# Second-layer cross attention: the order of its steps, its PSUM rooms, who copies the transposes, and the shape of the tail matmuls

## The chip, the core and the metric

The program runs on one core of a Trainium2 chip. The metric is device time in microseconds (us) of one execution; three runs of the kernel before took 2288.46, 2289.57 and 2291.0 us, so its median is 2289.57 us. One further execution was recorded by the hardware profiler.

## The reference

Six residual sub-layers run one after the other on x (2 batches x 1024 rows x 256 columns, float32), each followed by a layer norm. The change touches the fifth alone, a gated cross attention of 16 heads over 154 context rows:

```
logits  = einsum(q, k) * 64**-0.5 + bias        # bias: 2 x 16 x 1024 x 154, from memory
weights = where(mask, softmax(logits), 0)       # mask: the same shape
y       = einsum(weights, v)                    # 64 columns a head
gate    = sigmoid(x @ g_weights + g_bias)
x       = layernorm(x + (y * gate) @ o_weights + o_bias)
```

## The kernel before

The rows of x are cut into 16 tiles of 128. In the cross attention each tile g goes through the following named steps; every engine walks one common list of steps (`k.order`) in the same order and does its own part of each, so that list is the queue of each engine, written out by hand. Semaphores join the engines.

- `x.query g,0/1` (L1795, with x1q): two times four projections of 128x128 on TensorE (PE) into one PSUM bank, copied and scaled by ScalarE (ACT, L1877) to `xqT`.
- `x.score g,0/1/2` (L1814): the scores of 6, 6 and 4 heads. The contraction is 64 long, so two heads share the array by rows. VectorE (DVE, L1927) adds the bias and takes the maximum of each head; ACT (L1885) takes the exponential and its sum.
- `x.normal g,0/1`: DVE (L1935, L1936) masks eight heads, GpSimd (POOL, L1974, L1975) divides them by their sums. The first 128 context rows of each head go to `xPm`, the last 26 to `xPt`, four heads to a block of 128.
- `x.turn g,0..4` (L1823): five times four transposes on PE; turns 0 to 3 are those of the heads, turn 4 that of the tails. Each fills a PSUM bank that is copied to `xPT` (L1940), in the kernel before always by DVE.
- `x.gate g,0/1` (L1795, with x1g): projections as for the query; ACT (L1895) takes four tanh of each.
- `x.mix g,0/1`: the weighted sums. Each head's main part (L1849) has 128 rows and 64 columns of weights, so two heads share the array by columns. The tail part (L1838) of a pair of heads uses 64 rows of the array. In the kernel before all 16 main matmuls come first, into two banks, even pairs of heads in one and odd pairs in the other; then come the eight tail matmuls, two of them side by side in the two halves of the rows. DVE multiplies by the gate (L1945).
- `x.out g` (L1858): eight matmuls of 128x256; DVE (L1951) adds the residual (`r`). `stats`, `aggr`, `unit`, `turn 6`, `put`, `f.tile` are the layer norm of the tile and its transposed copy (L157, L161, L182 to L184, L171, L200, L218, L2110).

The steps of neighbouring tiles are interleaved: iteration g of the loop in `cross_order` holds the scores of tile g, the turns, gates and mixes of tile g-1 and the norm of tile g-2. Scores use PSUM banks 0 to 3, `x.out` and the norm share bank 7, and everything else goes through banks 4, 5 and 6. Which of the three a step uses is set by the table `CROSS_BANKS`; `cross_rooms` works out for each step which step used the bank last and so whose reading it has to wait for.

Of the kernel before, what the change touches and what calls it, by code (L numbers as in the profile page):

```python
# [10 lines left out]
ALU = mybir.AluOpType  # L11
# [12 lines left out]
HP = H // 2  # L24
# [36 lines left out]
class Order:  # L61
# [13 lines left out]
    def at(self, *step):  # L75
        return self.number[step]
# [1639 lines left out]


def cross_order(k):


    o = k.order
    o.add(("x.clear",), ("x.fetch", 1), ("x.query", 0, 0), ("x.query", 0, 1))
    for g in range(NT + 1):
        new, old = g < NT, g > 0
        if old:
            o.add(("x.turn", g - 1, 0), ("x.turn", g - 1, 1))
        if new:
            o.add(("x.score", g, 0))
        if old:
            o.add(("x.gate", g - 1, 0), ("x.turn", g - 1, 2), ("x.turn", g - 1, 3))  # L1730
        if new:
            o.add(("x.score", g, 1))
        if g > 1:
            o.add(("unit", 6, g - 2))
        if old:
            o.add(("x.gate", g - 1, 1), ("x.turn", g - 1, 4))
        if new:
            o.add(("x.score", g, 2), ("x.normal", g, 0))
        if g > 1:
            o.add(("turn", 6, g - 2), ("put", 6, g - 2), ("f.tile", g - 2))  # L1740
        if old:
            o.add(("x.mix", g - 1, 0), ("x.mix", g - 1, 1))
        if g + 1 < NT:
            o.add(("x.query", g + 1, 0), ("x.query", g + 1, 1))
        if new:
            o.add(("x.normal", g, 1))
        if old:
            o.add(("x.out", g - 1), ("r", 6, g - 1), ("stats", 6, g - 1), ("aggr", 6, g - 1))
        if g + 2 < NT:
            o.add(("x.fetch", g + 2))  # L1750
    T = NT - 1
    o.add(("unit", 6, T), ("turn", 6, T), ("put", 6, T), ("f.tile", T))
    o.meet()


CROSS_BANKS = {("x.turn", 0): 4, ("x.turn", 1): 5, ("x.gate", 0): 6, ("x.turn", 2): 4, ("x.turn", 3): 5, ("x.gate", 1): 4,
               ("x.turn", 4): 5, ("x.mix", 0): 6, ("x.mix", 1): 5, ("x.query", 0): 4, ("x.query", 1): 6}


def cross_rooms(k):  # L1760


    free, k.xroom = {}, {}
    for step in k.order.steps:
        name = {"x.query": "x.qT", "x.gate": "x.gT", "x.mix": "x.y", "x.turn": "x.pT"}.get(step[0])
        if name:
            bank = CROSS_BANKS[step[0], step[2]]
            k.xroom[step] = (bank, *free.get(bank, (name, 0)))
            free[bank] = (name, k.order.at(*step))


def cross_tensor(e, w, k):
    sem, at, PS = k.sem, k.order.at, k.PS

    def key(m):
        w.wait_ge("load.x1k", 16)
        w.wait_ge("x.kT", m - 1)
        for c in range(DC):
            y = e.matmul(PS[:, 4 + m % 2, 0:B * S2], k.x1w["k"][:, c, m * P:(m + 1) * P], k.ctxT[:, c, :], start=c == 0, stop=c == DC - 1)
        y.then_inc(sem("x.key"), 1)  # L1780

    def value(b, p0):
        n = at("x.value", b, p0)
        w.wait_ge("load.x1v", 16)
        w.wait_ge("value.done", B + n - 1)
        for tail in range(2):
            rw, lo = KT if tail else P, b * S2 + tail * P
            for c in range(DC):
                y = e.matmul(PS[0:rw, 6 + tail, :], k.ctxT[:, c, lo:lo + rw], k.x1w["v"][:, c, p0:p0 + 512], start=c == 0, stop=c == DC - 1)
        y.then_inc(sem("x.value"), 1)  # L1790

    def project(n, g, hf, bank):
        for q in range(4):
            for c in range(DC):
                y = e.matmul(PS[:, bank, q * P:(q + 1) * P], k.x1w[n][:, c, (4 * hf + q) * P:(4 * hf + q + 1) * P], k.XT[:, c, g * P:(g + 1) * P], start=c == 0, stop=c == DC - 1)  # L1795
        return y

    def query(g, hf):
        if g == 0:
            w.wait_ge("load.x1", 16 * 5)  # L1800
            w.wait_ge("value.done", 3 * B)
        bank, name, value = k.xroom["x.query", g, hf]
        w.wait_ge(name, value)
        project("q", g, hf, bank).then_inc(sem("x.query"), 1)

    def score(g, n):
        b = g // BT
        w.wait_ge("x.kT", HP)
        w.wait_ge("x.qT", at("x.query", g, 1))
        for h in range(GROUP * n, min(H, GROUP * (n + 1))):  # L1810
            m, r0 = h // 2, h % 2 * 64
            bank, c = score_place(k, g, n, h)
            w.wait_ge("x.max", score_count(k, g, n, h % 2) - 4)
            y = e.matmul(PS[:, bank, c], k.xqT[r0:r0 + 64, m, :], k.xkT[r0:r0 + 64, m, b * S2:(b + 1) * S2], start=True, stop=True, skip_group_check=True)  # L1814
        y.then_inc(sem("x.score"), 1)

    def turn(g, n):
        bank, name, value = k.xroom["x.turn", g, n]
        w.wait_ge("x.normal", at("x.normal", g, n // 2 if n < 4 else 1))
        w.wait_ge(name, value)  # L1820
        for q in range(4):
            src = k.xPm[:, 4 * n + q, :] if n < 4 else k.xPt[:, 4 * q:4 * q + 4, :].rearrange("p h j -> p (h j)")
            y = e.transpose(PS[:, bank, q * P:(q + 1) * P], src, k.ident[:, :])  # L1823
        y.then_inc(sem("x.turn"), 1)

    def gate(g, hf):
        bank, name, value = k.xroom["x.gate", g, hf]
        w.wait_ge(name, value)
        project("g", g, hf, bank).then_inc(sem("x.gate"), 1)

    def mix(g, tail):

        b = g // BT
        banks = [k.xroom["x.mix", g, n][0] for n in range(2)]
        if tail:
            for m in range(HP):
                r0 = m % 2 * 64
                y = e.matmul(PS[:, banks[m % 2], m // 2 * P:(m // 2 + 1) * P], k.xVt[b][r0:r0 + 64, m, :], k.xPT[r0:r0 + 64, 16 + m // 2, :],  # L1838
                             start=False, stop=True, skip_group_check=True)
                if m >= HP - 2:  # L1840
                    y.then_inc(sem("x.mix"), 1)
            return
        for n in range(2):
            w.wait_ge(*k.xroom["x.mix", g, n][1:])
        w.wait_ge("x.pT", at("x.turn", g, 4))
        for m in range(HP):
            for j in range(2):
                h = m * 2 + j
                e.matmul(PS[j * 64:(j + 1) * 64, banks[m % 2], m // 2 * P:(m // 2 + 1) * P], k.xV[b][:, h * 64:(h + 1) * 64], k.xPT[:, h, :],  # L1849
                         start=m < 2, stop=False, skip_group_check=True)  # L1850

    def out(g):
        w.wait_ge("x.y", at("x.mix", g, 1))
        if g:
            w.wait_ge("ln.r", at("r", 6, g - 1))
            w.wait_ge("ln.put", at("put", 6, g - 1))
        for m in range(HP):
            y = e.matmul(PS[:, 7, D:2 * D], k.xyT[:, m, :], k.x1o[:, m, :], start=m == 0, stop=m == HP - 1)  # L1858
        y.then_inc(sem("x.out"), 1)

    return {"x.key": key, "x.value": value, "x.query": query, "x.score": score, "x.turn": turn, "x.gate": gate, "x.mix": mix, "x.out": out}


def cross_scalar(e, w, k):
    sem, at, PS = k.sem, k.order.at, k.PS
# [31 lines left out]

    return {"x.setup": setup, "x.key": key, "x.query": query, "x.score": score, "x.gate": gate}


def cross_vector(e, w, k):
# [34 lines left out]
        e.tensor_tensor(k.xS[:, h0:h0 + 8, :], k.xS[:, h0:h0 + 8, :], k.xmk[g % 2][:, h0:h0 + 8, :], ALU.mult).then_inc(sem("x.rl"), 1)  # L1936

    def turn(g, n):
        w.wait_ge("x.turn", at("x.turn", g, n))
        e.tensor_copy(k.xPT[:, 4 * n:4 * n + 4, :].rearrange("p n q -> p (n q)"), PS[:, k.xroom["x.turn", g, n][0], :]).then_inc(sem("x.pT"), 1)  # L1940

    def mix(g, odd):
        w.wait_ge("x.mix", at("x.mix", g, odd))
        w.wait_ge("x.gT", at("x.gate", g, 1))
        e.scalar_tensor_tensor(k.xyT[:, odd:HP:2, :], k.xgT[:, odd:HP:2, :], 1.0, PS[:, k.xroom["x.mix", g, odd][0], :].rearrange("p (m q) -> p m q", m=4),  # L1945
                               ALU.add, ALU.mult).then_inc(sem("x.y"), 1)
# [472 lines left out]
```

## Time and profile before

| what | before |
|---|---|
| median of 3 runs | 2289.57 us |
| the profiled execution | 2288.46 us |
| its span, from first to last instruction | 2286.7 us |
| PE busy over the span | 1815.0 us, 79% |
| DVE, ACT, POOL busy | 1445.2, 934.0, 501.3 us |
| the cross attention's tile loop | from 1746 to 2073 us of the span |

The profiled execution is the fastest of the three. Busy shares over the whole span are means over six sub-layers with different limits; what the change touches is a stretch of some 327 us. In it the matmul records come in twos, since one float32 matmul is recorded as two: a row of the trace says x16 where the program has eight matmuls.

### The profile page before, as it was taken

The numbers are of one execution on the slowest core, as the hardware profiler recorded it, in microseconds if no ns is written. First come the engines' busy times: TensorE is split into PE (matmuls) and PEld (weight loads), VectorE is DVE, ScalarE is ACT, GpSimd is POOL, SyncE is SP. The second block draws the span as 40 slices with busy tenths as digits, with TensorE's granted clock in tenths as the row PEclk, the third lists the DMA queues.
The fourth block names the chain that finished last, engine by engine and source line by source line (L and its number), as shares of the span: only waits on it lengthen the run. The fifth ranks groups of instructions, "written<-read, shape, count | busy, mean of one in ns | idle before, by whom it ended". The sixth has DMA issues, their size and how long they took to land.

```text
span 2286.7 us, 34566 instructions
## 1 busy us (share of the span) xinstructions
PE 1815.0 (79%) x12969; PEld 1302.1 (57%) x12969; DVE 1445.2 (63%) x4633; ACT 934.0 (41%) x2211; POOL 501.3 (22%) x554
## 2 busy tenths in 40 slices
PE   4447666776677868998999789989887999998808
PEld 1335555655564435665666566666665899884306
DVE  4887787778723685565555345555654666663595
ACT  3413323332334742444444224444513555553662
POOL 3011110111010012333233223333321333330002
PEclk9667777877887987999999999999999999999958
DMA  4000000000000012000000000000032333310001
GB/s 146 1 1 1 1 1 1 1 1 1 1 1 1 13 30 74 1 1 1 1 1 1 1 1 1 1 1 1 1 122 56 85 84 84 84 29 1 0 0 37
DMA packets 86312, 49.82 MB, mean 22 GB/s; under 512 B 40205, under 2 KB 83905, under 8 KB 85953
## 3 DMA queue, kind: packets, MB, share of 16 engines
q1 hardware_dynamic: 79361, 47.05, 8.0%
q8 instruction: 103, 1.69, 0.3%
q10 hardware_dynamic: 6784, 0.56, 0.3%
q14 instruction: 64, 0.52, 0.1%
HBM read 45.50 MB, written 2.10 MB: 21 GB/s over the span
## 4 chain that ended last, share of the span: by engine, by line
PE 56%; DVE 23%; ACT 10%; issue 3%; POOL 2%; POOLq 0%; DVEq 0%; ACTq 0%
PE PS L1501 6%; PE PS L1795 5%; PE PS L1531 5%; PE PS L1518 4%; DVE sq L645 4%; DVE nx L642 4%; ACT px L1569 3%; PE PS L1468 3%; PE PS L1486 3%; PE PS L1476 3%; PE PS L2208 2%; PE PS L1546 2%; PE PS L1858 2%; PE PS L852 2%; PE PS L1814 2%
## 5 line engine op out<-in xcount | busy, mean ns | idle before, releaser
L1651 POOL TENSOR_SCALAR px<-px,crl 128x128 f32<-128x128 f32 (+7 forms) x128 | 239.8, 1874 | 461.1 <-DVE crl L1627 461.1
L1569 ACT ACTIVATE px<-PS,cnm 128x128 f32<-128x128 f32 (+7 forms) x256 | 187.6, 737 | 252.0 <-DVE cnm L1611 252.0
L1611 DVE TENSOR_REDUCE cnm<-PS 128x1 f32<-128x128 f32 (+7 forms) x256 | 181.9, 752 | 82.0 <-PE PS L1506 81.9
L182 POOL TENSOR_SCALAR rstd<-mv 128x1 f32<-128x1 f32 x128 | 41.3, 323 | 866.5 <-DVE mv L161 866.4
L645 DVE TENSOR_SCALAR sq<-nx 128x4 f32<-128x4 f32 x1024 | 183.1, 179 | 35.0
L642 DVE TENSOR_TENSOR_SCAN nx<-sq 128x6 f32<-128x6 f32 x1024 | 181.8, 178 | 34.7 <-SPq L2275 2.3
L1518 PE MATMUL PS<-ident,px 128*128 128x128 f32 x1152 | 160.5, 280 | 35.3 <-DVE pT L1619 33.5
L1518 PEld LDWEIGHTS PS<-ident,px 128*128 128x128 f32 x1152 | 130.7, 143 | 81.2 <-DVE pT L1619 37.3
L1501 PE MATMUL PS<-kT,qT 64*128 64x512 f32 (+3 forms) x768 | 159.5, 519 | 14.5 <-ACT px L1569 14.5
L1531 PE MATMUL PS<-pT,V 128*64 128x128 f32 x2304 | 159.1, 285 | 5.4 <-DVE pT L1619 5.3
L1885 ACT ACTIVATE YT<-YT,xnm 128x154 f32<-128x154 f32 x256 | 104.8, 414 | 92.9 <-DVE xnm L1927 92.9
L1531 PEld LDWEIGHTS PS<-pT,V 128*64 128x64 f32 x2304 | 128.0, 140 | 20.1 <-DVE pT L1619 7.9
L1619 DVE COPY pT<-PS 128x512 f32<-128x512 f32 (+1 forms) x160 | 98.6, 633 | 49.0 <-PE PS L1518 47.5
L1577 ACT COPY pT<-PS 128x512 f32<-128x512 f32 (+1 forms) x160 | 86.5, 542 | 95.8 <-PE PS L1518 95.1
L937 ACT ACTIVATE nqT<-PS,x0qs 128x128 f32<-128x128 f32 x128 | 36.5, 367 | 170.4 <-PE PS L873 128.3
L1501 PEld LDWEIGHTS PS<-kT,qT 64*128 64x128 f32 x768 | 65.6, 187 | 66.7 <-issue 48.2
L865 PE MATMUL PS<-nkT,nqT 32*128 32x154 f32 x512 | 56.0, 353 | 59.6 <-DVE nnm L998 48.1
L1974 POOL TENSOR_TENSOR YT<-YT,xrl 128x1024 f32<-128x1024 f32 x32 | 60.7, 1898 | 174.9 <-DVE YT L1936 174.9
L865 PEld LDWEIGHTS PS<-nkT,nqT 32*128 32x128 f32 x512 | 40.2, 209 | 73.9 <-DVE nnm L998 57.4
L184 POOL TENSOR_TENSOR rstd<-rstd,neghalf 128x1 f32<-128x1 f32 x128 | 78.1, 610 | 10.6
L200 PE MATMUL PS<-ident,X 128*128 128x128 f32 x128 | 30.5, 335 | 59.3 <-DVE X L171 58.7
L691 PE MATMUL PS<-XT,W1T 128*128 128x256 f32 x256 | 67.1, 420 | 11.9 <-ACT XT L215 11.9
(314 smaller groups left out, 3826.4 us busy)
## 6 DMA issues: line engine op xcount, KB each, us to landing
xbs<-in_fside_Bx16xSxS SPq DMA_DIRECT2D x8, 1232.0 KB, 6.5
fsrc<-in_fside_Bx16xSxS SPq DMA_DIRECT2D x8, 1232.0 KB, 6.7
xmk<-in_mask_Bx16xSxS_bk SPq DMA_DIRECT2D x8, 308.0 KB, 8.3
fsrc<-in_mask_Bx16xSxS_bk SPq DMA_DIRECT2D x8, 308.0 KB, 8.5
X<-in_x SPq DMA_DIRECT2D x1, 2048.0 KB, 11.9
w<-in_L_attn_W_ffn SPq DMA_DIRECT2D x2, 1024.0 KB, 11.7
t<-in_L_ffn_w SPq DMA_DIRECT2D x2, 1024.0 KB, 11.3
out<-xs SPq DMA_DIRECT2D x16, 128.0 KB, 1.7
```

The source lines that it names most:

```text
L642: e.tensor_tensor_scan(k.nx[:, :], d0, d1, 0.0, ALU.mult, ALU.add).then_inc(sem("rec.scan"), 1)
L645: e.tensor_scalar(o, bass.AP(k.nx, 2, [[6, P], [0, 2], [3, 2]]), 10.0, -10.0, ALU.min, ALU.max).then_inc(sem("rec.clip"), 1)
L865: y = e.matmul(PS[:, 4 + j, m % 3 * S2:(m % 3 + 1) * S2], k.nqT[32 * j:32 * j + 32, n % 2, m, :], k.nkT[32 * j:32 * j + 32, m, b, 0:S2], s ...
L1501: e.matmul(PS[:, causal_bank(qt, h) + k0 // 512, 0:k1 - k0], k.qT[s][rows_, qt * P:(qt + 1) * P], k.kT[s][rows_, k0:k1], start=True, stop= ...
L1518: y = e.transpose(PS[:, bank, q * P:(q + 1) * P], k.px[ring][:, h, j * P:(j + 1) * P], k.ident[:, :])
L1531: y = e.matmul(PS[h * 64:(h + 1) * 64, 6, qt % 4 * P:(qt % 4 + 1) * P], k.V[s][:, j, h * 64:(h + 1) * 64], k.pT[ring][:, (1 - h) * (qt + 1 ...
L1569: e.activation(k.px[n % 2][:, h, 0:width], src, ACT.Exp, bias=k.cnm[:, n % 4, h:h + 1], accum_out=k.cl[:, n % 4, h:h + 1]).then_inc(sem("c ...
L1611: e.tensor_reduce(k.cnm[:, n % 4, h:h + 1], src, AX.X, ALU.max, negate=True).then_inc(sem("c.max"), 1)
L1619: e.tensor_copy(k.pT[ring][:, 4 * i:4 * i + len(group), :].rearrange("p b q -> p (b q)"), PS[:, k.room["ct", u, qt, i][0], 0:len(group) * ...
L1651: e.tensor_scalar(k.px[n % 2][:, 0, 0:width], k.px[n % 2][:, 0, 0:width], k.crl[:, n % 4, 0:1], None, ALU.mult).then_inc(sem("c.normal0"), 1)
L1795: y = e.matmul(PS[:, bank, q * P:(q + 1) * P], k.x1w[n][:, c, (4 * hf + q) * P:(4 * hf + q + 1) * P], k.XT[:, c, g * P:(g + 1) * P], start ...
L1885: y = e.activation(k.xS[:, h, :], k.xS[:, h, :], ACT.Exp, scale=-1.0, bias=k.xnm[:, h:h + 1], accum_out=k.xsm[:, h:h + 1])
```

## The change

It does four things, all in the cross attention.

1. The order of steps in an iteration. The queries of a tile stand directly ahead of its first scores and no longer behind the mix of the tile before; `x.out` stands directly behind `x.mix`; turns 2, 3 and 4 stand together; the second `x.normal` stands behind `x.out` and `r`; `stats` and `aggr` of a tile stand in the iteration after.
2. The table of banks is gone: the steps that use banks 4, 5 and 6 take them in turn, so each waits for the reading of what was put there three such steps before.
3. Turns 1 and 3 are copied by ACT, turns 0, 2 and 4 by DVE. Each kind has its own semaphore.
4. `x.mix g,hf` makes the four pairs of heads of its half, in one bank, and puts the tail matmul of a pair directly behind its two main ones. The tail matmul takes all 128 rows (the rows of `xVt` that belong to other heads hold zeros). ACT's gate and DVE's product wait for their own half only.

```diff
-    o.add(("x.clear",), ("x.fetch", 1), ("x.query", 0, 0), ("x.query", 0, 1))
+    o.add(("x.clear",), ("x.fetch", 1))
     for g in range(NT + 1):
         new, old = g < NT, g > 0
+        if new:
+            o.add(("x.query", g, 0), ("x.query", g, 1), ("x.score", g, 0))
+        if g > 1:
+            o.add(("stats", 6, g - 2), ("aggr", 6, g - 2))
         if old:
-            o.add(("x.turn", g - 1, 0), ("x.turn", g - 1, 1))
-        if new:
-            o.add(("x.score", g, 0))
-        if old:
-            o.add(("x.gate", g - 1, 0), ("x.turn", g - 1, 2), ("x.turn", g - 1, 3))
+            o.add(("x.turn", g - 1, 0), ("x.turn", g - 1, 1), ("x.gate", g - 1, 0))
         if new:
             o.add(("x.score", g, 1))
         if g > 1:
             o.add(("unit", 6, g - 2))
         if old:
-            o.add(("x.gate", g - 1, 1), ("x.turn", g - 1, 4))
+            o.add(*[("x.turn", g - 1, n) for n in range(2, 5)], ("x.gate", g - 1, 1))
         if new:
             o.add(("x.score", g, 2), ("x.normal", g, 0))
         if g > 1:
             o.add(("turn", 6, g - 2), ("put", 6, g - 2), ("f.tile", g - 2))
         if old:
-            o.add(("x.mix", g - 1, 0), ("x.mix", g - 1, 1))
-        if g + 1 < NT:
-            o.add(("x.query", g + 1, 0), ("x.query", g + 1, 1))
+            o.add(("x.mix", g - 1, 0), ("x.mix", g - 1, 1), ("x.out", g - 1), ("r", 6, g - 1))
         if new:
             o.add(("x.normal", g, 1))
-        if old:
-            o.add(("x.out", g - 1), ("r", 6, g - 1), ("stats", 6, g - 1), ("aggr", 6, g - 1))
...
-            bank = CROSS_BANKS[step[0], step[2]]
+            bank = 4 + len(k.xroom) % 3
             k.xroom[step] = (bank, *free.get(bank, (name, 0)))
-            free[bank] = (name, k.order.at(*step))
+            free[bank] = (name, value)
...
+def turn_copied(k, step):
+
+    g, n = step[1:]
+    return ("x.pT.scalar", 2 * g + n // 2 + 1) if n % 2 else ("x.pT.vector", 3 * g + n // 2 + 1)
...
+        bank, name, value = k.xroom["x.mix", g, hf]
+        w.wait_ge(name, value)
+        for n in (3, 4):
+            w.wait_ge(*turn_copied(k, ("x.turn", g, n)))
+        for q in range(4):
+            m = 4 * hf + q
             for j in range(2):
                 h = m * 2 + j
+                e.matmul(PS[j * 64:(j + 1) * 64, bank, q * P:(q + 1) * P], k.xV[b][:, h * 64:(h + 1) * 64], k.xPT[:, h, :], start=True, stop=False, skip_group_check=True)
+            y = e.matmul(PS[:, bank, q * P:(q + 1) * P], k.xVt[b][:, m, :], k.xPT[:, 16 + m // 2, :], start=False, stop=True, skip_group_check=True)
+        y.then_inc(sem("x.mix"), 1)
...
+    def turn(g, n):
+        if n % 2:
+            w.wait_ge("x.turn", at("x.turn", g, n))
+            e.copy(k.xPT[:, 4 * n:4 * n + 4, :].rearrange("p n q -> p (n q)"), PS[:, k.xroom["x.turn", g, n][0], :]).then_inc(sem("x.pT.scalar"), 1)
...
-            w.wait_ge("x.y", at("x.mix", g - 1, 1))
+            w.wait_ge("x.y", at("x.mix", g - 1, hf))
```

This is what stands on PE around the mix of one tile before. L200 is the transpose of the normed tile, L1849 the main and L1838 the tail part of the mix, L1795 the query, L1858 the output, L1823 the turns, L1814 the scores.

```order
L1814 MATMUL PS<-xkT,YT 128x154 x4
L200 MATMUL PS<-ident,X 128x128 x2
L1849 MATMUL PS<-YT,xV 64x128 x16
L1838 MATMUL PS<-YT,xVt 128x128 x8
L1795 MATMUL PS<-XT,x1q 128x128 x16
L1858 MATMUL PS<-x1o,WzT 128x256 x8
L1823 MATMUL PS<-ident,YT 128x128 x8
L1814 MATMUL PS<-xkT,YT 128x154 x6
```

This is the end of the mix of one tile and what follows on PE in the changed kernel. L1840 is the main and L1841 the tail part, L1850 the output, L1794 the query (x1q) and the gate (x1g), L1813 the scores, L1822 the turns.

```order
L1840 MATMUL PS<-YT,xV 64x128 x2
L1841 MATMUL PS<-YT,xVt 128x128
L1840 MATMUL PS<-YT,xV 64x128 x2
L1841 MATMUL PS<-YT,xVt 128x128
L1850 MATMUL PS<-x1o,WzT 128x256 x8
L1794 MATMUL PS<-XT,x1q 128x128 x16
L1813 MATMUL PS<-xkT,YT 128x154 x6
L1822 MATMUL PS<-ident,YT 128x128 x8
L1794 MATMUL PS<-XT,x1g 128x128 x8
```

The pair of rows of L1840 and L1841 comes eight times for each tile. The query, which stood between the tail part and the output, now stands between the output and the scores, and the turns have gone from ahead of the scores to behind them.

On ACT one tile reads as follows in the changed kernel: L1869 is the copy of the query, L1877 the exponentials, L1883 the copies of turns 1 and 3, L1892 the tanh of the gate, L218 the copy of the normed tile.

```order
L1869 ACTIVATE YT<-PS 128x512 x2
L1877 ACTIVATE YT,xsm<-YT,xnm 128x154 x6
L1883 COPY YT<-PS 128x512
L1892 ACTIVATE WzT<-PS,x1gb 128x128 x4
L1877 ACTIVATE YT,xsm<-YT,xnm 128x154 x6
L1883 COPY YT<-PS 128x512
L1892 ACTIVATE WzT<-PS,x1gb 128x128 x4
L1877 ACTIVATE YT,xsm<-YT,xnm 128x154 x4
L218 COPY XT<-PS 128x2x128
```

Before it was the same without the two rows of L1883. Both copies stand behind six exponentials.

## Rows read from the trace of the kernel before

**Rows 1.** Busy time by stretch: length, five engines, granted clock, DMA share, GB/s.

```profile
1800.00:1820.00 20.00, 20.00 (x187) 18.04 (x186) 13.12 (x48) 10.53 (x44) 6.83 (x8) 1.00 0.36 80
...
1200.00:1220.00 20.00, 17.70 (x158) 12.44 (x158) 13.51 (x24) 9.79 (x21) 8.44 (x3) 1.00 0.01 2
1340.00:1360.00 20.00, 16.71 (x110) 12.34 (x112) 9.35 (x19) 5.33 (x10) 6.27 (x4) 0.91 0.00 0
```

**Rows 2.** Timeline of PE, one tile: start, us, engine, line, out<-in, count [idle before].

```profile
1900.58 1.04 PE L1823 MATMUL PS<-ident,YT 128*128 128x128 f32 x8
1901.55 1.06 PE L1814 MATMUL PS<-xkT,YT 64*128 64x154 f32 x12
1902.54 2.05 PE L1795 MATMUL PS<-XT,x1g 128*128 128x128 f32 x16
1904.42 1.04 PE L1823 MATMUL PS<-ident,YT 128*128 128x128 f32 x8
...
1908.80 0.79 PE L1814 MATMUL PS<-xkT,YT 64*128 64x154 f32 x8
1909.52 0.44 PE L200 MATMUL PS<-ident,X 128*128 128x128 f32 x2
1909.89 1.97 PE L1849 MATMUL PS<-YT,xV 128*64 128x128 f32 x32
1911.79 1.16 PE L1838 MATMUL PS<-YT,xVt 64*128 64x128 f32 x16
1912.88 3.84 PE L1795 MATMUL PS<-XT,x1q 128*128 128x128 f32 x32
1916.55 3.62 PE L1858 MATMUL PS<-x1o,WzT 128*128 128x256 f32 x16
1920.01 0.71 PE L1823 MATMUL PS<-ident,YT 128*128 128x128 f32 x5
```

**Rows 3.** Timeline of PE in the self attention ahead of it.

```profile
1504.23 0.44 PE L1531 MATMUL PS<-pT,V 128*64 128x128 f32 x4 [0.35 <-DVE pT L1619]
1504.60 2.05 PE L1486 MATMUL PS<-wvT,XT 128*128 128x128 f32 x16
```

**Rows 4.** Timeline of ACT and DVE in the same tile.

```profile
1906.49 0.32 DVE L1927 CUSTOM_DVE_ANT_0 YT<-PS,xbs 128x154 f32<-128x154 f32 x1
...
1907.39 0.42 ACT L1885 ACTIVATE YT<-YT,xnm 128x154 f32<-128x154 f32 x1
...
1907.93 0.41 DVE L171 TENSOR_SCALAR X<-r,mv,rstd 128x256 f32<-128x256 f32 x1
...
1909.84 1.11 ACT L1895 ACTIVATE WzT<-PS,x1gb 128x128 f32<-128x128 f32 x4
```

**Rows 5.** Timeline at the loop's two ends: three waits of PE that nothing covers.

```profile
1750.84 1.84 PE L1814 MATMUL PS<-xkT,YT 64*128 64x154 f32 x24 [0.78 <-ACT YT L1877]
...
2061.69 1.97 PE L1849 MATMUL PS<-YT,xV 128*64 128x128 f32 x32 [0.66 <-ACT WzT L1895]
...
2066.12 3.72 PE L1858 MATMUL PS<-x1o,WzT 128*128 128x256 f32 x16 [1.37 <-DVE WzT L1945]
```

**Rows 6.** Groups of instructions, 1800 to 2080 us: busy us, mean ns of one | idle before.

```profile
L1974 POOL TENSOR_TENSOR YT<-YT,xrl 128x1024 f32<-128x1024 f32 x27 | 51.2, 1898 | 140.6 <-DVE YT L1936 140.6
L1940 DVE COPY YT<-PS 128x512 f32<-128x512 f32 x70 | 45.3, 681 | 16.8 <-PE PS L1823 16.8
L1936 DVE TENSOR_TENSOR YT<-YT,fsrc 128x1232 f32<-128x1232 f32 x14 | 20.8, 1483 | 0.0
```

**Rows 7.** Timeline at the loop's first tiles and at its end.

```profile
1763.13 1.75 PE L1823 MATMUL PS<-ident,YT 128*128 128x128 f32 x8 [4.96 <-POOL fsrc L1975]
...
1766.65 2.11 PE L1795 MATMUL PS<-XT,x1g 128*128 128x128 f32 x16
...
2038.51 2.05 PE L1795 MATMUL PS<-XT,x1g 128*128 128x128 f32 x16
...
2069.88 0.42 DVE L1951 SCALAR_TENSOR_TENSOR r<-PS,X 128x256 f32<-128x256 f32 x1 [3.81 <-PE PS L1858]
```

More of the change, by code:

```diff
@@ L1741, in cross_order @@
         if old:
-            o.add(("x.mix", g - 1, 0), ("x.mix", g - 1, 1))
-        if g + 1 < NT:
-            o.add(("x.query", g + 1, 0), ("x.query", g + 1, 1))
+            o.add(("x.mix", g - 1, 0), ("x.mix", g - 1, 1), ("x.out", g - 1), ("r", 6, g - 1))
         if new:
             o.add(("x.normal", g, 1))
-        if old:
-            o.add(("x.out", g - 1), ("r", 6, g - 1), ("stats", 6, g - 1), ("aggr", 6, g - 1))
-        if g + 2 < NT:
-            o.add(("x.fetch", g + 2))
+            if g + 2 < NT:
+                o.add(("x.fetch", g + 2))
     T = NT - 1
-    o.add(("unit", 6, T), ("turn", 6, T), ("put", 6, T), ("f.tile", T))
+    o.add(("stats", 6, T), ("aggr", 6, T), ("unit", 6, T), ("turn", 6, T), ("put", 6, T), ("f.tile", T))
     o.meet()
-CROSS_BANKS = {("x.turn", 0): 4, ("x.turn", 1): 5, ("x.gate", 0): 6, ("x.turn", 2): 4, ("x.turn", 3): 5, ("x.gate", 1): 4,
-               ("x.turn", 4): 5, ("x.mix", 0): 6, ("x.mix", 1): 5, ("x.query", 0): 4, ("x.query", 1): 6}
 def cross_rooms(k):
@@ L1764, in cross_rooms @@
     for step in k.order.steps:
-        name = {"x.query": "x.qT", "x.gate": "x.gT", "x.mix": "x.y", "x.turn": "x.pT"}.get(step[0])
+        name = {"x.query": "x.qT", "x.gate": "x.gT", "x.mix": "x.y"}.get(step[0])
+        value = k.order.at(*step)
+        if step[0] == "x.turn":
+            name, value = turn_copied(k, step)
         if name:
-            bank = CROSS_BANKS[step[0], step[2]]
+            bank = 4 + len(k.xroom) % 3
             k.xroom[step] = (bank, *free.get(bank, (name, 0)))
-            free[bank] = (name, k.order.at(*step))
+            free[bank] = (name, value)
+def turn_copied(k, step):
+    g, n = step[1:]
+    return ("x.pT.scalar", 2 * g + n // 2 + 1) if n % 2 else ("x.pT.vector", 3 * g + n // 2 + 1)
 def cross_tensor(e, w, k):
@@ L1829, in gate, with mix @@
         project("g", g, hf, bank).then_inc(sem("x.gate"), 1)
-    def mix(g, tail):
+    def mix(g, hf):
         b = g // BT
[L1834 to L1846, printed above, removed]
+        bank, name, value = k.xroom["x.mix", g, hf]
[4 more added lines that the diff above has]
+            m = 4 * hf + q
             for j in range(2):
                 h = m * 2 + j
-                e.matmul(PS[j * 64:(j + 1) * 64, banks[m % 2], m // 2 * P:(m // 2 + 1) * P], k.xV[b][:, h * 64:(h + 1) * 64], k.xPT[:, h, :],
-                         start=m < 2, stop=False, skip_group_check=True)
+                e.matmul(PS[j * 64:(j + 1) * 64, bank, q * P:(q + 1) * P], k.xV[b][:, h * 64:(h + 1) * 64], k.xPT[:, h, :], start=True, stop=False, skip_group_check=True)
+            y = e.matmul(PS[:, bank, q * P:(q + 1) * P], k.xVt[b][:, m, :], k.xPT[:, 16 + m // 2, :], start=False, stop=True, skip_group_check=True)
+        y.then_inc(sem("x.mix"), 1)
     def out(g):
@@ L1896, in gate @@
         y.then_inc(sem("x.gT"), 1)
-    return {"x.setup": setup, "x.key": key, "x.query": query, "x.score": score, "x.gate": gate}
+    return {"x.setup": setup, "x.key": key, "x.query": query, "x.score": score, "x.turn": turn, "x.gate": gate}
 def cross_vector(e, w, k):
@@ L1938, in turn, with mix @@
     def turn(g, n):
[L1939 to L1946, printed above, removed]
+        if n % 2 == 0:
+            w.wait_ge("x.turn", at("x.turn", g, n))
+            e.tensor_copy(k.xPT[:, 4 * n:4 * n + 4, :].rearrange("p n q -> p (n q)"), PS[:, k.xroom["x.turn", g, n][0], :]).then_inc(sem("x.pT.vector"), 1)
+    def mix(g, hf):
+        w.wait_ge("x.mix", at("x.mix", g, hf))
+        w.wait_ge("x.gT", at("x.gate", g, hf))
+        blocks = slice(4 * hf, 4 * hf + 4)
+        e.scalar_tensor_tensor(k.xyT[:, blocks, :].rearrange("p m q -> p (m q)"), k.xgT[:, blocks, :].rearrange("p m q -> p (m q)"), 1.0,
+                               PS[:, k.xroom["x.mix", g, hf][0], :], ALU.add, ALU.mult).then_inc(sem("x.y"), 1)
     def r(L, T):
```

## The prediction

> **What bounds the kernel now.** I read the busy time by stretch first, since the share over the whole span mixes six sub-layers. In the cross attention's tile loop PE is busy 20.00 of 20 us at a granted clock of 1.00 (the 2.4 GHz level), while DVE has 13.12, ACT 10.53 and POOL 6.83 [rows 1]. So here, and only here as far as this change goes, time is PE work: a microsecond added to PE in a tile is a microsecond of the kernel, and one taken from DVE or ACT is worth nothing as long as PE does not wait for it.
>
> The timeline of PE then gives the price of each step. I take the distance from the start of one group to the start of the next, which holds whatever is lost between them. From 1900.58 to 1920.01 one tile passes in 19.43 us without an idle entry [rows 2]: two turns 0.97, six heads of scores 0.99, half a gate 1.88, four heads of scores 0.72, the two transposes of L200 0.37, main part of the mix 1.90, tail part 1.09, query 3.67, output 3.46 [rows 2].
>
> What can be had from these beside the prices is the cost of changing how the array is divided. 32 records of the query cost 3.67 and 16 of the gate 1.88, so a record of 128 columns costs 0.112 us. Two transposes of L200, entered from row-divided scores and left towards the column-divided mix, took 0.37, though two records would be 0.22: 0.15 goes on the change in and out [rows 2]. In the self attention four column-divided records in front of a group that takes the whole array took 1504.60 - 1504.23 = 0.37 us [rows 3], where 32 such records cost 1.90 here [rows 2]; the difference over 28 records gives 0.055 for one, so again 0.22 of work and 0.15 of change.
>
> **The mix (part 4).** Before: 1.90 + 1.09 = 2.99 us a tile. After: eight times a column-divided pair (4 records, 0.37 by rows 3) and a whole-array tail (2 records, 0.37 by L200, the nearest row: same count, same kinds of neighbour). That is 8 x 0.74 = 5.92, less some 0.07 since the last tail is followed by the output, which also takes the whole array: 5.85. The mix costs 2.86 us more on PE, all of it on the path. Of this, 16 records at 0.112 instead of 1.09 is 0.7, and 16 entries and exits the rest. Bounds: with changes that cost nothing, 8 x (0.22 + 0.22) = 3.55, which is +0.56; with 0.15 paid at each of the 16 changes singly, 3.55 + 2.4 = 5.95 to 6.4 if an exit comes on top, which is +3.4.
>
> This is where two rules of the Trainium skill pull apart. "TensorE: Matmul & The Clock Gate", section "Step-by-step: what each phase is for", says that the engine pulls the loading of weights ahead of matmuls in flight; by it the short groups would lose nothing and the mix would cost 3.55. "TensorEngine Tiling (Array Packing)", section "Key Properties", says that changing the tiling mode drains the engine; the 0.15 us of L200 [rows 2] is on its side, and the sum would be the 5.85 that the rows give.
>
> **The order (parts 1 and 2).** It adds no PE work; it takes away cover. I walk one iteration, counting from where PE is through with the first scores (t = 0).
>
> - *The copy of the query.* The scores come directly behind the query and need both halves copied by ACT. The same sequence stands at the loop's start, uncovered: PE idle for 0.78 us [rows 5]. Before, the output (3.46) lay over it. Wait: 0.8.
> - *The second copy ring.* PE: turns 0 and 1 and the gate to 2.75, second scores to 3.85, turn 2 to 4.3, turn 3 to 4.7. ACT: its first exponential starts 0.9 after DVE's first maximum (1906.49 to 1907.39), six take 2.45 (1907.39 to 1909.84) [rows 4], so with 0.1 for the hand-over they end at 3.45; the copy of turn 1 follows, about 0.6, and four tanh, 1.1 [rows 4], to 5.15. Turn 4 needs the bank of that gate half, three users back; the hand-over is 0.1 (the 0.66 wait of rows 5 is the same hand-over, tanh to PE). It starts at 5.25: wait 0.55.
> - *Second half of the gate.* It takes the bank of turn 2, which DVE copies behind six maxima (1.44 by rows 4, from 3.95 to 5.4), the `unit` of the older tile (0.41, L171 in rows 4) and then 0.68 for the copy [rows 6]: 6.5. PE has been free since 5.7 (turn 4 done): wait 0.85. Queued behind it are the last scores, the whole mix and the output.
> - *The product with the gate.* The output follows the mix at once and needs DVE's second product. At the loop's end, uncovered, PE sat 1.37 us for two products [rows 5]; the first is now made during the second half of the mix, which leaves 1.37 - 0.6 = 0.75. Before, the query (3.67) lay over this.
>
> Together 2.95 us a tile. The other bank waits of the walk come out met: the first mix half needs turn 3, copied by ACT behind the second six exponentials at 8.2, and PE is there at 9.65; DVE's masking of the first eight heads ends near 12, the first half of the mix at 12.6. The second `x.normal`, now behind the output and `r`, ends on POOL about a microsecond before the next t = 0 (DVE 1.48, POOL 1.9 and 0.5 [rows 6]) and is needed at 3.85 of the next. Its release also starts the next fetch of bias and mask some 2 us later in the iteration than before, with a whole iteration left until they are read: nothing. `stats` and `aggr` go to where DVE waits anyway.
>
> **The copies (part 3).** Two copies of 0.68 [rows 6] leave DVE, two of about 0.6 come to ACT. In the stretch PE is never idle for a copy [rows 1], so the gain is nothing; without this split the waits of 0.55 and 0.85 would merely be others. Cost taken: 0, with the ACT side already in the walk. Bounds: -0.2 to +0.6 a tile, if the copy held up the tanh by its whole length.
>
> **The sum.** A tile goes from 19.43 to 19.43 + 2.86 + 2.95 = 25.24, +5.8. From the first scores of tile 1 (1766.65) to those of tile 15 (2038.51) [rows 7] there are 14 such periods: +81.3. At the start the first scores of tile 1 now run in the idle time ahead of the first turns (4.96 us idle [rows 7]); before, turns and scores took from 1763.13 to 1766.65. Some 1.8 of it is won, the rest being the slower clock of those first matmuls. At the end, before, 2069.88 - 2038.51 = 31.4 us go from tile 15's first scores to the last `r`. After: output of tile 14 done at 19.8 (a period without query, wait and scores); turn 2 of tile 15 waits for the masking behind `r` (0.5 + 1.7 on DVE, 2.4 on POOL) until 24.5; three turns 1.3, gate 1.9, L200 0.4, mix 5.85, product 0.75, output 3.46: 38.1. That is +6.7. Sum: 81.3 - 1.8 + 6.7 = +86 us, against the profiled execution's 2288.46 (span 2286.7 and 1.8 around it): 2374.7. The median of the runs is 1.1 above that execution, so I predict 2376 us. A change below 0.2% (4.6 us) could not be told from none.
>
> **Rivals.**
>
> - *Changes of division are free* (the first rule above). The mix costs 3.55: 16 x 2.3 = 37 us less, 2339. For it: weight loads do overlap inside a group. Against: every change in rows 2 has its price. 5%.
> - *The waits are covered after all.* If the copies and the products came earlier than my walk says, only PE work counts: 86 less about 15 x 2.95 = 42 us, 2332. For it: DVE and ACT are each idle a third or more of the stretch [rows 1]. Against: idle on average does not help an in-order queue, and two of the four waits are in the trace as they stand [rows 5]. 7%.
> - *The clock falls.* PE would be busy 22.3 of 25.2 us, 17.7 in 20, in five pieces. A stretch with 17.70 had 1.00, one with 16.71 had 0.91 [rows 1]. At 0.91 22.3 us of work take 2.2 more: 16 x 2.2 = 35 us on top, 2411. 11%.
> - *Not slower.* The place is the mix: if a whole-array tail record could run at the column-divided spacing of 0.055 beside the pair that comes next, the mix would be 48 x 0.055 = 2.64, under the 2.99 of before, by 0.35 x 16 = 6 us: 2284, provided that the waits are covered as well. It decides from the point where the mix costs less than 2.99 and the waits less than what is left. Against: 32 whole-array records in a row never came closer than 0.112 [rows 2]. 2%, half of it within 0.2% of before.
>
> **How the numbers follow.** The forecast has 75%, with a range of its own of 2352 to 2396: the mix between +2.3 and +3.4 a tile and the four waits between 2.0 and 3.8 together. The range for 8 in 10 takes in half of the slow clock and stops short of the two cases near 2335: 2344 to 2408. Slower by over 0.2% has the forecast and the first three rivals, 98%; same 1%, faster 1%.
>
> **What would show it.** In the changed kernel's timeline one tile should take near 25.2 us from scores to scores; PE busy near 17.7 of 20; the mix near 5.85 us between its first main record and the output less the wait; and four waits of PE, in this order of size: the gate projection for DVE's copy, the scores for ACT's query copy, the output for DVE's product, turn 4 for ACT's tanh. The granted clock should stay at 1.00. I am wrong in the first term if the mix takes 3.6 or over 6.5, in the second if the waits sum to less than 2, and altogether if the stretch's PE is still at 20 of 20.

## The result

The changed kernel is slower: 2384.72 us (median of 4 runs, 2383.77 to 2385.86) against 2290.28 for the kernel before in the runs beside it, a ratio of 1.0413 with a 95% interval of 1.0396 to 1.0432, so +94 us where +86 was forecast. The profiled execution took 2380.69 us with a span of 2378.9, so by the spans the change is +92.2.

The busy time by stretch of the changed kernel (columns as in [rows 1]):

```profile
1800.00:1820.00 20.00, 18.48 (x146) 15.15 (x142) 8.34 (x31) 6.40 (x26) 6.25 (x7) 1.00 0.35 80
1820.00:1840.00 20.00, 17.72 (x130) 14.03 (x132) 8.02 (x25) 7.36 (x29) 5.46 (x5) 1.00 0.07 17
```

PE, which was at 20.00 of 20 [rows 1], is now at 17.7 to 18.5 and does some 130 to 146 matmul records in the time of 187, still at a granted clock of 1.00. The timeline of PE over one tile (the counterpart of [rows 2]):

```profile
1912.05 3.73 PE L1794 MATMUL PS<-XT,x1q 128*128 128x128 f32 x32
1916.47 1.06 PE L1813 MATMUL PS<-xkT,YT 64*128 64x154 f32 x12 [0.69 <-ACT YT L1869]
1917.45 1.09 PE L1822 MATMUL PS<-ident,YT 128*128 128x128 f32 x8
1918.38 1.95 PE L1794 MATMUL PS<-XT,x1g 128*128 128x128 f32 x16
1920.27 1.06 PE L1813 MATMUL PS<-xkT,YT 64*128 64x154 f32 x12
1921.25 1.09 PE L1822 MATMUL PS<-ident,YT 128*128 128x128 f32 x8
1922.57 0.66 PE L1822 MATMUL PS<-ident,fsrc 128*128 128x128 f32 x4 [0.23 <-ACT WzT L1892]
1923.86 2.05 PE L1794 MATMUL PS<-XT,x1g 128*128 128x128 f32 x16 [0.64 <-DVE YT L1938]
1925.85 0.79 PE L1813 MATMUL PS<-xkT,YT 64*128 64x154 f32 x8
...
1926.94 0.44 PE L1840 MATMUL PS<-YT,xV 128*64 128x128 f32 x4
1927.31 0.49 PE L1841 MATMUL PS<-YT,xVt 128*128 128x128 f32 x2
1927.73 0.44 PE L1840 MATMUL PS<-YT,xV 128*64 128x128 f32 x4
```

Four idle entries stand where there was none (the fourth, ahead of the output, is in the next fence), and the mix is eight pairs that start 0.79 us apart (the first pair and the main part of the second are shown). The chain of waits names what each of the four waits ends on, and shows the period: scores end at 1916.47 + 1.06 here and at 1942.07 + 1.06 one tile on, 25.60 us, against 19.43 before. Its columns are start, length, what:

```profile
1932.89 0.43 PE PS L1841 x2
1933.35 0.70 DVE WzT L1944
...
1934.09 3.72 PE PS L1850 x16
1937.81 3.58 PE PS L1794 x32
1941.42 0.61 ACT YT L1869
...
1942.07 1.06 PE PS L1813 x12
```

DVE's product and ACT's query copy, which used to run beside the query and the output, are now links of the chain.

### The profile page after: what moved, and what is told of

The parts are those of the page before. It is cut to its first block, busy times and chain, and to the rows that moved or that the text cites. A ratio compares the mean times of both kernels' runs of the same rounds, so it can differ in the third digit from the quotient of the medians.

```text
span 2378.9 us, 34582 instructions
## 1 busy us (share of the span) xinstructions
PE 1873.8 (79%) x12969; PEld 1323.1 (56%) x12969; DVE 1422.3 (60%) x4601; ACT 952.9 (40%) x2243; POOL 501.1 (21%) x554
## 4 chain that ended last, share of the span: by engine, by line
PE 55%; DVE 25%; ACT 10%; issue 4%; POOL 2%; POOLq 0%; DVEq 0%; ACTq 0%
PE PS L1501 6%; PE PS L1794 5%; PE PS L1531 5%; PE PS L1518 4%; DVE sq L645 4%; DVE nx L642 4%; ACT px L1569 3%; PE PS L1468 3%; PE PS L1486 3%; PE PS L1476 3%; PE PS L1850 3%; PE PS L2207 2%; PE PS L1841 2%; PE PS L1546 2%; PE PS L1840 2%
## 5 line engine op out<-in xcount | busy, mean ns | idle before, releaser
L1877 ACT ACTIVATE YT<-YT,xnm 128x154 f32<-128x154 f32 x256 | 104.9, 415 | 38.2 <-DVE xnm L1924 38.2
L1869 ACT ACTIVATE YT<-PS 128x512 f32<-128x512 f32 x32 | 19.0, 596 | 169.8 <-PE PS L1794 169.8
L865 PEld LDWEIGHTS PS<-nkT,nqT 32*128 32x128 f32 x512 | 40.2, 209 | 73.9 <-DVE nnm L998 57.4
L200 PE MATMUL PS<-ident,X 128*128 128x128 f32 x128 | 30.5, 335 | 59.3 <-DVE X L171 58.8
```

The costliest lines, as they stand in the source:

```text
L865: y = e.matmul(PS[:, 4 + j, m % 3 * S2:(m % 3 + 1) * S2], k.nqT[32 * j:32 * j + 32, n % 2, m, :], k.nkT[32 * j:32 * j + 32, m, b, 0:S2], s ...
```

## The experiments

All times are medians. The kernel before measured 2289.5 us beside the first four, 2288.0 beside the next three and 2288.3 beside the last three.

**1. The changed mix alone, in the kernel before.**

```diff
-    def mix(g, tail):
+    def mix(g, hf):
...
-        for m in range(HP):
+        for q in range(4):
+            m = 4 * hf + q
             for j in range(2):
                 h = m * 2 + j
...
+            y = e.matmul(PS[:, bank, q * P:(q + 1) * P], k.xVt[b][:, m, :], k.xPT[:, 16 + m // 2, :], start=False, stop=True, skip_group_check=True)
```

> The kernel before with the changed mix alone (whole-array tail behind each pair of heads, one bank per half); order, bank table and copies as before. My theory, that the mix is dear by its changes of array division: 8 x (0.37 + 0.42) = 6.3 us instead of 2.99, all on PE, which is at 20 of 20 us there: +3.3 x 16 = +53, about 2343 us, with a period of 22.7 us and no new wait of PE, since the query still covers DVE's product. Rival, that most of the loss is in the order and a change of division is nearly free: 8 x 0.44 = 3.55, +9 us, 2299. Second rival: the added PE time hides DVE work that was late before; nothing in the trace of before was late, so it would show as less than +53 with an idle entry gone.

Measured: 2340.88 us, ratio 1.022 (1.0205 to 1.0235), +51. The timeline of PE:

```profile
1912.22 0.44 PE L1840 MATMUL PS<-YT,xV 128*64 128x128 f32 x4
...
1918.10 0.49 PE L1841 MATMUL PS<-YT,xVt 128*128 128x128 f32 x2
1918.42 3.74 PE L1795 MATMUL PS<-XT,x1q 128*128 128x128 f32 x32
1922.00 3.19 PE L1850 MATMUL PS<-x1o,WzT 128*128 128x256 f32 x14
```

From the first main record to the query go 6.2 us, and no entry has idle time: 6.2 - 2.99 = 3.2. The query, now behind a group that takes the whole array as it does, costs 3.58 (1918.42 to 1922.00) and no longer 3.67, so 3.1 is left for each of 16 tiles, 50 of the 51 us. The mix is a term by itself.

**2. The mix undone, in the changed kernel.** The changed order, banks and copies with the mix of before.

```diff
-    def mix(g, hf):
+    def mix(g, tail):
...
+        if tail:
+            for m in range(HP):
+                r0 = m % 2 * 64
...
```

> The changed kernel with the mix of before (all main matmuls in two banks, then the row-divided tails); order, rotating banks and split copies as changed. My theory: the mix falls from 6.3 to 2.99 less an exit, but both products of DVE now come behind it, so PE waits 1.37 instead of 0.78 ahead of the output: from the first main record to the output 7.15 becomes 4.3, -2.85 x 16 = -45, about 2339 us. Rival, that terms simply add: -53, 2332. Second rival, that the order alone accounts for nearly all of the 94 us: no more than -10, 2375.

Measured: 2338.05 us, ratio 1.0216 (1.0201 to 1.0231): 47 us less than the changed kernel, and 49 more than before with the mix of before. So the mix costs about as much as everything else in the change together (order, banks and copies). PE around the mix:

```profile
1915.20 1.97 PE L1849 MATMUL PS<-YT,xV 128*64 128x128 f32 x32
1917.10 1.16 PE L1837 MATMUL PS<-YT,xVt 64*128 64x128 f32 x16
1919.64 3.72 PE L1858 MATMUL PS<-x1o,WzT 128*128 128x256 f32 x16 [1.37 <-DVE WzT L1951]
```

From 1915.20 to the output at 1919.64 are 4.4 us where the changed kernel has 7.15 (1926.94 to 1934.09). The wait for DVE is 1.37, as at the loop's end before [rows 5], and not 0.78, since both products now come behind the mix. The changed halves do serve this order: they take 0.6 us a tile from a wait that the order makes, which is why 51 and 49 add up to more than 94.

**3. The tails of a half grouped.** The same matmuls, four changes of the array's division in the mix of a tile instead of 16.

```diff
             for j in range(2):
                 h = m * 2 + j
-                e.matmul(PS[j * 64:(j + 1) * 64, bank, q * P:(q + 1) * P], k.xV[b][:, h * 64:(h + 1) * 64], k.xPT[:, h, :], start=True, stop=False, skip_group_check=True)
+                e.matmul(PS[j * 64:(j + 1) * 64, bank, q * P:(q + 1) * P], k.xV[b][:, h * 64:(h + 1) * 64], k.xPT[:, h, :], start=q == 0, stop=False, skip_group_check=True)
+        for q in range(4):
+            m = 4 * hf + q
             y = e.matmul(PS[:, bank, q * P:(q + 1) * P], k.xVt[b][:, m, :], k.xPT[:, 16 + m // 2, :], start=False, stop=True, skip_group_check=True)
```

> The changed kernel, but in each half the four whole-array tails stand behind the eight main matmuls, so the array changes its division 4 times a tile instead of 16. The arithmetic is the same. My theory, that the change of division costs about 0.15 to 0.19 us: a half takes 16 x 0.055 + 0.15 + 8 x 0.112 + 0.17 = 2.1 instead of 3.15 us, -2.1 a tile, -33, about 2351. Rival, that a tail of the whole array is slow by itself (0.21 a record instead of 0.112): only the eight exits from the column division go, 6 of them saved at 0.15, -0.9 a tile, -14, 2370. Second rival: no difference, 2385.

Measured: 2349.36 us, ratio 1.0261 (1.0244 to 1.0278), 35 us less than the changed kernel. The timeline of PE:

```profile
1916.60 1.09 PE L1840 MATMUL PS<-YT,xV 128*64 128x128 f32 x16
1917.62 1.16 PE L1843 MATMUL PS<-YT,xVt 128*128 128x128 f32 x8
1918.71 1.09 PE L1840 MATMUL PS<-YT,xV 128*64 128x128 f32 x16
1919.74 1.16 PE L1843 MATMUL PS<-YT,xVt 128*128 128x128 f32 x8
1921.67 3.50 PE L1852 MATMUL PS<-x1o,WzT 128*128 128x256 f32 x15 [0.78 <-DVE WzT L1946]
```

A half is 1.02 + 1.09 = 2.11 us where four interleaved pairs take 3.15. Eight tail records take 1.09, two take 0.42 (1927.31 to 1927.73 above): 0.67 over six records is 0.112 for one, just that of the projections. A tail is therefore not slow by itself; about 0.19 is lost once for each group of tails, and 0.15 once for each group of mains. The rival that gave 2370 falls. The diff also changes which main matmuls carry `start=True`, and no run changes that alone; but the scores all carry it, and they cost (0.99 - 0.72) / 4 = 0.067 us for a record of 154 columns [rows 2], no more than 0.055 for 128 columns comes to, so there is no sign that the flag costs anything.

**4. The query back behind the mix, in the changed kernel.**

```diff
-            o.add(("x.query", g, 0), ("x.query", g, 1), ("x.score", g, 0))
+            o.add(("x.score", g, 0))
...
-            o.add(("x.mix", g - 1, 0), ("x.mix", g - 1, 1), ("x.out", g - 1), ("r", 6, g - 1))
+            o.add(("x.mix", g - 1, 0), ("x.mix", g - 1, 1))
+        if g + 1 < NT:
+            o.add(("x.query", g + 1, 0), ("x.query", g + 1, 1))
+        if old:
+            o.add(("x.out", g - 1), ("r", 6, g - 1))
```

> The changed kernel with the query of the next tile moved back between mix and output. My theory: the waits for ACT's query copy (0.8) and for DVE's product (0.8) go under the query and the output, 1.65 a tile; but DVE now comes to the first maxima of a tile 1.1 us late, behind r and the second masking, which shifts ACT's copy of turn 1 and its tanh by as much, so that PE reaches the second half of the gate about 0.3 later: -1.35 x 15 = -20, about 2364 us. Rival, that the waits just go: -25, 2360. Second rival, that they move whole to turns 3 and 4: 2385.

Measured: 2357.07 us, ratio 1.0296 (1.028 to 1.0311), 28 us less than the changed kernel, somewhat more than any theory had. The timeline of PE, from one mix to the next:

```profile
1896.24 0.44 PE L1844 MATMUL PS<-YT,xV 128*64 128x128 f32 x4
...
1909.57 1.06 PE L1817 MATMUL PS<-xkT,YT 64*128 64x154 f32 x12
...
1915.39 0.66 PE L1826 MATMUL PS<-ident,YT 128*128 128x128 f32 x4 [0.39 <-ACT YT L1887]
1916.42 0.66 PE L1826 MATMUL PS<-ident,fsrc 128*128 128x128 f32 x4 [0.37 <-ACT WzT L1896]
1916.96 2.05 PE L1798 MATMUL PS<-XT,x1g 128*128 128x128 f32 x16
...
1920.04 0.44 PE L1844 MATMUL PS<-YT,xV 128*64 128x128 f32 x4
```

The waits for the query copy and for the product are gone. Turn 3 now waits for ACT's copy and turn 4 longer for its tanh, while the gate's own wait for DVE has gone under those two. The period between the mixes is 1920.04 - 1896.24 = 23.80 us, -1.80, and all of it lies between the mix and the first scores: from there to the mix are 10.47 us here (1909.57 to 1920.04) as in the changed kernel (1916.47 to 1926.94). I had PE reach the second half of the gate 0.3 later, and it comes to it no later. So that step of my theory failed, and the rival that the two waits just go (1.65 a tile, 2360) came nearest; the remaining 0.15 of the 1.80 it did not have either.

**5. The order of before, in the changed kernel.** The whole of `cross_order` is that of before; mix, rotating banks and split copies stay.

```diff
...
-            o.add(*[("x.turn", g - 1, n) for n in range(2, 5)], ("x.gate", g - 1, 1))
+            o.add(("x.gate", g - 1, 1), ("x.turn", g - 1, 4))
...
```

> The changed kernel with the step order of before; its mix, its rotating banks and its split copies stay. The mix alone measured +51. My theory: with the order of before the query covers copy and product, so both 0.8 us waits go; but in that order the rotation gives the second half of the gate the bank of the first half, which ACT frees only after six exponentials and four tanh, about 0.8 us after PE comes to it, where the bank table gave it that of a turn long copied. So +51 and 0.8 x 15 = 12: about 2353 us, with one new wait of PE on ACT at the gate. Rival, that the rotation costs nothing with this order: 2341. Second rival, that the split of the copies gains by itself: under 2339.

Measured: 2347.13 us, ratio 1.026 (1.0244 to 1.0275): 38 less than the changed kernel and 9 more than the mix alone by the ratios (1.026 against 1.022). PE has one wait:

```profile
1911.69 1.06 PE L1819 MATMUL PS<-xkT,YT 64*128 64x154 f32 x12
1913.46 2.05 PE L1800 MATMUL PS<-XT,x1g 128*128 128x128 f32 x16 [0.72 <-ACT WzT L1898]
```

It is where it was expected, at the second half of the gate, on ACT's tanh of the first. The rotation of banks is not free either: it hurts the order of before. A tile takes 23.34 us from query to query (1899.85 to 1923.19) against 22.54 with the mix alone (1895.88 to 1918.42), so the wait costs the 0.8 that were expected; the medians show 9 us of those 12, and the two intervals leave some 5 us of room. What the table of before would do under the changed order no run shows. By the table turns 3 and 4 both use bank 5, and there they stand next to each other, so turn 4 would have to wait for the copy of turn 3.

**6. All turn copies on VectorE, in the changed kernel.**

```diff
-    return ("x.pT.scalar", 2 * g + n // 2 + 1) if n % 2 else ("x.pT.vector", 3 * g + n // 2 + 1)
+    return "x.pT.vector", 5 * g + n + 1
...
-        if n % 2:
+        if False:
...
-        if n % 2 == 0:
+        if True:
```

> The changed kernel with all five turn copies on VectorE again. My theory: ACT's tanh comes 0.57 us earlier, so turn 4 no longer waits (0.45), but the second half of the gate still waits for DVE's copy of turn 2 at the same time as now, so the wait moves there and the time stays: 2385 us, within 2. Rival, that the wait of turn 4 goes: -0.45 x 15 = -7, 2378. Second rival, that the split was worth its copies: two more DVE copies a tile, +0.68 x 15 = +10, 2395.

Measured: 2381.57 us (2380.0 to 2385.11), ratio 1.0409 (1.0394 to 1.0425), which lies inside the interval of the changed kernel: 3 us less by the medians, 1 by the ratios, and neither clear of the noise. The waits of PE, in the stretch from 1800 to 2050 us (total us, times, longest):

```profile
PE PS L1794 <- DVE YT L1938: 9.7, 9, 1.1
PE PS L1850 <- DVE WzT L1944: 7.8, 10, 0.8
PE PS L1813 <- ACT YT L1869: 6.9, 10, 0.7
```

The wait of turn 4 for ACT is gone and that of the gate for DVE is 1.1 instead of 0.64: the same time under another name. From scores to scores a tile takes 1943.09 - 1917.49 = 25.60 us, as in the changed kernel.

**7. The split copies alone, in the kernel before.** Turns 1 and 3 on ScalarE.

```diff
+    def turn(g, n):
+        if n % 2:
+            w.wait_ge("x.turn", at("x.turn", g, n))
+            e.copy(k.xPT[:, 4 * n:4 * n + 4, :].rearrange("p n q -> p (n q)"), PS[:, k.xroom["x.turn", g, n][0], :]).then_inc(sem("x.pT.scalar"), 1)
...
```

> The kernel before with turns 1 and 3 copied by ScalarE, nothing else changed. My theory: PE is at 20 of 20 us and waits for no copy, so nothing: 2289.5 us, within 2; DVE busy falls and ACT busy rises by 1.2 to 1.4 a tile. Rival, that ACT's copy of turn 3, behind the four tanh, holds up turn 4: up to +0.5 x 15 = +8, 2297. Second rival, that relieving DVE wins something at the loop's ends: -2.

Measured: 2289.79 us (10 runs), ratio 1.0005 (0.9996 to 1.0015): nothing, as a PE at 20 of 20 us demands.

**8 to 10. Groups moved in the kernel before.** The transposes of the normed tile moved beside turn 4 (one group fewer), the row-divided tails moved ahead of the mains (as many groups as before), and both.

```diff
             o.add(("x.gate", g - 1, 1), ("x.turn", g - 1, 4))
+        if g > 1:
+            o.add(("turn", 6, g - 2))
         if new:
             o.add(("x.score", g, 2), ("x.normal", g, 0))
         if g > 1:
-            o.add(("turn", 6, g - 2), ("put", 6, g - 2), ("f.tile", g - 2))
+            o.add(("put", 6, g - 2), ("f.tile", g - 2))
```

```diff
...
         for m in range(HP):
...
+            r0 = m % 2 * 64
+            e.matmul(PS[:, banks[m % 2], m // 2 * P:(m // 2 + 1) * P], k.xVt[b][r0:r0 + 64, m, :], k.xPT[r0:r0 + 64, 16 + m // 2, :],
+                     start=m < 2, stop=False, skip_group_check=True)
```

> The kernel before with the transposes of the normed tile (L200) moved ahead of the last four heads of scores, beside turn 4, with which they share the undivided array. My theory, a change of division costs some 0.15 us on PE: one fewer going in and one fewer out of the undivided array for each of 14 tiles, 0.1 to 0.15 x 14 = -1.5 to -2, 2287.7 us. Rival: no difference, 2289.5. Second rival: L200 comes before the normed tile is ready (0.4 us of room in the trace of before) and PE waits: +0.2 x 14 = +3, 2292.

> The kernel before with the row-divided tail matmuls ahead of the main ones in the mix, the tails opening the accumulation. The number of changes of division is the same as before (L200, rows, columns, query). My theory: no difference beyond 1 us, 2289.5. Rival, that the entry into a row-divided group costs more than that into a column-divided one, or that it is dearer to leave: up to 0.1 x 16 = 1.6 either way.

> Both: L200 beside turn 4, and the row-divided tails of the mix directly behind the row-divided last scores, so that these two share one division. Two changes of division fewer a tile than before (7 instead of 9). My theory: 0.15 x 2 x 15 = -4.5, about 2285 us, faster than both kernels. Rival, that only a change to or from the undivided array costs: -2, 2287.5. Second rival, nothing: 2289.5.

Measured, 11 runs each: the early transposes 2285.27 us, ratio 0.9987 (0.9978 to 0.9995); the tails first 2288.41, ratio 0.9999 (0.9991 to 1.0008); both 2286.71, ratio 0.9991 (0.9982 to 1.0). The first is faster than the kernel before, by 3 us, which is small but clear of the noise. The second is the same time as before, and the third is 2 us faster, at the edge of the noise, where 4.5 were expected. PE in the first:

```profile
1899.91 1.06 PE L1816 MATMUL PS<-xkT,YT 64*128 64x154 f32 x12
...
1907.07 0.38 PE L200 MATMUL PS<-ident,X 128*128 128x128 f32 x2
1907.38 0.79 PE L1816 MATMUL PS<-xkT,YT 64*128 64x154 f32 x8
1908.11 1.97 PE L1851 MATMUL PS<-YT,xV 128*64 128x128 f32 x32
...
1919.19 1.06 PE L1816 MATMUL PS<-xkT,YT 64*128 64x154 f32 x12
```

From first scores to first scores a tile takes 1919.19 - 1899.91 = 19.28 us where it was 19.43 [rows 2]: 0.15 for one group fewer, some 2 us over the loop. L200 and scores have changed places, so the scores now stand directly ahead of the mains.

With both edits a second change should have gone as well, and it did not: a tile takes 1921.99 - 1902.72 = 19.27 us, as with the first edit alone. The timeline of PE in that kernel, and the loading of the tails' weights (PEld) below it:

```profile
1910.18 0.79 PE L1816 MATMUL PS<-xkT,YT 64*128 64x154 f32 x8
1910.91 1.16 PE L1851 MATMUL PS<-YT,xVt 64*128 64x128 f32 x16
...
1910.88 1.00 PEld L1851 LDWEIGHTS PS<-YT,xVt 64*128 64x128 f32 x16
```

The scores and the tails divide the array alike, and still the scores take 0.73 us to the next group, as they do in front of a column-divided one (0.73 in the fence above it). So what is lost between groups is not explained whole by the change of division: joining two row-divided groups won nothing, taking an undivided group from between two divided ones won 0.15. The rival that only a change to or from the undivided array costs has about the right time (-2 us, measured -1.6), but scores took 0.72 ahead of an undivided group [rows 2] and 0.73 ahead of a column-divided one, so one change costs what the other does. The loads of the tails start 0.03 us ahead of their first matmul, so they were hardly pulled ahead of it here either. What holds the row-divided group up there I have not settled.

## Why the prediction was right, and where it was off

- *What bounds it.* Right: PE work and PE waits are the time in this stretch. Copies moved between DVE and ACT were worth nothing in either kernel (experiments 6 and 7).
- *The mix.* Right in mechanism, too small in size: 5.85 forecast, 8 x 0.79 = 6.3 found (6.2 in experiment 1, where the query follows at once). The failed step is the price of the tail group, which I took from L200 (0.37) as the nearest row; it took 0.42. The weight loads tell them apart (columns as in [rows 6]):

```profile
L1841 PEld LDWEIGHTS PS<-YT,xVt 128*128 128x128 f32 x174 | 25.9, 188 | 14.9 <-issue 14.9
...
L1840 PEld LDWEIGHTS PS<-YT,xV 128*64 128x64 f32 x344 | 17.0, 134 | 10.9 <-issue 1.7
...
L200 PEld LDWEIGHTS PS<-ident,X 128*128 128x128 f32 x20 | 2.0, 140 | 1.6 <-issue 1.6
```

  A load of the tail lasts 188 ns and one of a transpose 140, and the first load of a group stands free behind the change; the 48 ns between them are the 0.05 that was missing. The mains fit this: their loads last 134 ns, and a group of them loses 0.15 as the transposes do. That is an inference from durations, not a run of its own. Over eight pairs it is 0.4 us a tile, 6 of the 8 us by which the forecast was short. L1841 also shows the gap itself: 14.9 us of idle weight loading in the 11 tiles of the stretch, 0.17 ahead of each tail group.
- *Free changes, the rule of pulling loads ahead.* This rival (2339) fell with experiments 1 and 3. Inside a group the Trainium skill's "TensorE: Matmul & The Clock Gate", section "Step-by-step: what each phase is for", is borne out, since in experiment 3 eight tail records in a row, each with a load of 186 to 192 ns, add 0.112 each. Across groups the trace sides with the Trainium skill's "TensorEngine Tiling (Array Packing)", section "Key Properties", with the 0.17 us ahead of L1841. That section gives the change of mode as the reason for the drain; experiment 10 shows the same loss between two groups of one mode, so the change cannot be the only reason, and the measurement decides.
- *The walk of the four waits.* Right to within 0.15 us each. With t = 0 at 1917.45 I had turn 4 at 5.25 and the second gate half at 6.55; they start at 5.12 and 6.41. The mix was to start at 9.65 and does at 9.49 (the forecast's own prices, 6.55 + 1.88 + 0.72 + 0.37, give 9.52). I had the four waits summing to 2.95; counted against the work, the trace has 0.45, 0.85, 0.85 and 0.8. Only their order by idle entry was off: output 0.78, scores 0.69, gate 0.64, turn 4 0.23, where I had put the gate first. These entries sum to 2.34 and not 2.95, since PE's records still count as busy for part of each wait; that is why PE is busy 18.1 of 20 us (108.63 in 1780 to 1900 us) and not the 17.7 forecast.
- *The clock.* It was 1.00 from 1780 to 2030 us; that rival (2411) fell. The stretch from 1760 to 1780 us has 0.91, and it has 0.91 in the kernel before as well.
- *Covered waits, and not slower.* Both fell: the waits are in the trace, and no whole-array record ran closer than 0.112.
- *The ends.* Forecast -1.8 and +6.7. At the start the first turns stand at 1762.91 instead of scores ending at 1766.65, -3.7. Of this the first period gave a microsecond back (26.6 instead of 25.6): it lies in the stretch with a granted clock of 0.91, and its first turns and gate half take 1767.36 - 1762.91 = 4.45 us instead of 2.82. These rows and those of the end:

```profile
1762.91 1.78 PE L1822 MATMUL PS<-ident,YT 128*128 128x128 f32 x8 [1.57 <-POOL fsrc L1974]
...
1789.46 1.09 PE L1822 MATMUL PS<-ident,YT 128*128 128x128 f32 x8
...
2122.25 1.09 PE L1822 MATMUL PS<-ident,YT 128*128 128x128 f32 x8
...
2147.01 1.09 PE L1822 MATMUL PS<-ident,YT 128*128 128x128 f32 x8 [1.74 <-POOL fsrc L1974]
...
2149.30 2.05 PE L1794 MATMUL PS<-XT,x1g 128*128 128x128 f32 x16 [0.75 <-DVE YT L1938]
...
2162.41 0.42 DVE L1950 SCALAR_TENSOR_TENSOR r<-PS,X 128x256 f32<-128x256 f32 x1 [3.81 <-PE PS L1850]
```

  From 2122.25 to 2162.41 are 40.2 us against 31.4 [rows 7], +8.8: the wait on POOL ends as forecast (turn 2 starts 24.8 after the first scores, 24.5 forecast), two mixes are longer by 0.4 each, and the gate's 0.75 for DVE's copy, behind the `unit` of the older tile, I had not counted there.
- The sum by the spans: from 1762.91 to 2122.25 are 359.3 us where before 271.9 went by, +87.5, less 3.7 at the start, plus 8.8 at the end: 92.6, of the 92.2 between the spans.

## What to carry to other kernels

Where one in-order engine is full, price a reordering by what it uncovers: each hand-over to another engine (copy, product) needs something of at least its length behind it in the full engine's queue, and a wait taken away at one step can reappear at the next, as from turn 4 to the gate in experiment 6. Count changes of the array's division like instructions: here each small group lost 0.15 to 0.19 us, so interleaving mains and tails pair by pair cost 35 us that grouping gave back with the same matmuls. Judge a bank rotation together with the order of steps: under the order of before it made a new wait of 0.8 us a tile.

## What the runs showed of the hardware that was not expected

A group of two whole-array float32 records between column-divided ones took 0.42 us and eight of them 1.09, so the loss of 0.19 is per group and above the 0.15 of two transposes there. Two neighbouring groups that divide the array by rows alike (four heads of scores, then the tails) stood no closer, 0.73 us, than the same scores in front of a column-divided group, 0.73.
